# Expert loop with weights and rows fetched ahead, four banks and Gelu buffers, and an out-projection in eight banks

## The diff under test

The weights of six slots instead of four are buffered, and the first six are fetched, with the first two pairs of rows, ahead of all exponentials. All eight exponentials sit in the loop. The up product runs three slots ahead of the down product, over four banks and four Gelu buffers. The comparison of each row's choice with the experts' numbers is made in four parts, and the count over them comes after two projections instead of eight. The routing weights are computed ahead of scores(0). O, wdT and b2r move into rows of K that are no longer read, so b2r is loaded later. The out-projection uses eight banks, with the bias products first.

```diff
-    NWB = 4
+    NWB, NHID, LEAD = 6, 4, 3
+    UP = (0, 1, 5, 7)
...
-    COUNT_AT, EXP_ROW = 8, 13
-    DENSE_AT = 6
-    ATT_AT = (30, 50, 70, 91, 112, 133)
-    EXP_AT = (None, 20, 38, 58, 78, 98, 118, 142)
-    X_AT = 112
+    COUNT_AT, EXP_ROW = 2, 8
+    DENSE_AT = 40
+    ATT_AT = (42, 54, 74, 93, 113, 132)
+    EXP_AT = (14, 29, 48, 68, 87, 107, 126, 143)
+    X_AT, BEHIND = 112, 10
...
-        O = sb("O", [P, QC, D])
...
-        xT = sb("xT", [P, 2, 2 * P])
-        hid = sb("hid", [P, 2, F])
+        xT = sb("xT", [P, 3, 2 * P])
+        hid = sb("hid", [P, NHID, F])
...
+        O, wdT, b2r = K[:, 0:QC], K[:, QC:QC + NT // 4], K[:, QC + NT // 4:2 * QC + NT // 4]
...
-                if i >= 8:
-                    store_y(i - 8, got.pop(i - 8))
+                if i >= BEHIND:
+                    store_y(i - BEHIND, got.pop(i - BEHIND))
                 load_x(i, got[i])
                 if i == X_AT:
+                    sp.wait_ge(s_ready, 4)
+                    sp.dma_start(b2r, io["b2r"].rearrange("p (a d) -> p a d", a=4)).then_inc(b2_in, 16)
...
             def count():
-                pe.wait_ge(hot_ready, 1)
+                pe.wait_ge(hot_ready, NCH)
...
+            def out_bank(g):
+                return (0, 1, 2, 3, 4, 5, 7, 6)[g]
+
+            def bias_out(g):
+                for t in range(4 * g, 4 * g + 4):
+                    nc.tensor.matmul(PA[:, out_bank(g), (t % 4) * D:(t % 4 + 1) * D], wdT[:, g], b2r[:, t % 4],
+                                     start=(t % 4 == 0), stop=False, skip_group_check=True)
+
             def project_out(g):
...
-                if g >= 1:
-                    pe.wait_ge(out_added, g)
                 for t in range(4 * g, 4 * g + 4):
-                    at = PA[:, 7, (t % 4) * D:(t % 4 + 1) * D]
-                    nc.tensor.matmul(at, attT[:, t * P:(t + 1) * P], woT[:], start=True, stop=False)
-                    last = nc.tensor.matmul(at, wdT[:, g], b2r[:, t % 4], start=False, stop=True)
+                    last = nc.tensor.matmul(PA[:, out_bank(g), (t % 4) * D:(t % 4 + 1) * D],
+                                            attT[:, t * P:(t + 1) * P], woT[:],
+                                            start=False, stop=(t % 4 == 3), skip_group_check=True)
...
+            def up_ahead(j):
+                if j % 2 == 1 and (j + 3) // 2 < NPAIR:
+                    turn_in((j + 3) // 2)
+                up_product(j)
+
             turn_in(0)
-            up_product(0)
+            turn_in(1)
+            for j in range(LEAD):
+                up_ahead(j)
             pe.wait_ge(w2_in, 64)
             for j in range(NS):
-                if j % 2 == 0 and j // 2 + 1 < NPAIR:
-                    turn_in(j // 2 + 1)
-                if j + 1 < NS:
-                    up_product(j + 1)
+                if j + LEAD < NS:
+                    up_ahead(j + LEAD)
                 down_product(j)
...
+            for g in range(NT // 4 - 1):
+                bias_out(g)
             for n in range(len(ATT_AT), NQ):
                 turn_att(n)
-            for g in range(NT // 4):
+            pe.wait_ge(attT_kept, NQ)
+            for g in range(NT // 4 - 1):
                 project_out(g)
+            bias_out(NT // 4 - 1)
+            project_out(NT // 4 - 1)
...
-            exponential(0)
             act.wait_ge(table_ready, 1)
...
-            for i in range(NWB):
+            for i in range(4):
                 load_w1(i)
-            act.wait_ge(w_in, 48)
             keep_in(0)
+            for i in range(4, NWB):
+                load_w1(i)
+            keep_in(1)
+            act.wait_ge(w_in, 32)
             for j in range(NS):
                 gelu(j)
+                if j % 2 == 0 and j // 2 + 2 < NPAIR:
+                    keep_in(j // 2 + 2)
                 if j + NWB < NS:
                     load_w1(j + NWB)
-                if j % 2 == 0 and j // 2 + 1 < NPAIR:
-                    keep_in(j // 2 + 1)
-                if j % 2 == 0 and j >= 2:
-                    keep_y(j // 2 - 1)
+                if j % 2 == 0 and j >= 4:
+                    keep_y(j // 2 - 2)
...
-                return last
+                link(last)
+                some = [P, TOP, E, CH]
+                link(nc.vector.tensor_copy(bestf[:, at], besti[:, at, 0:TOP]))
+                nc.vector.tensor_tensor(hot[:, :, :, at], bc(bestf[:, at].rearrange("p t k -> p k t").unsqueeze(2), some),
+                                        bc(iota_f[:].unsqueeze(1).unsqueeze(3), some), ALU.is_equal).then_inc(hot_ready, 1)
...
+            weights()
             scores(0)
-            weights()
...
-                nc.vector.tensor_tensor(at, at, PA[:, 7], ALU.add).then_inc(out_added, 1)
+                nc.vector.tensor_tensor(at, at, PA[:, (0, 1, 2, 3, 4, 5, 7, 6)[g]], ALU.add).then_inc(out_added, 1)
```

More of the change, by code:

```diff
@@ L171, in layer0 @@
         xin = sb("xin", [P, 8, D])
-        xT = sb("xT", [P, 2, 2 * P])
-        hid = sb("hid", [P, 2, F])
+        xT = sb("xT", [P, 3, 2 * P])
+        hid = sb("hid", [P, NHID, F])
         yo = sb("yo", [P, 8, D])
-        wdT = sb("wdT", [P, NT // 4, P])
-        b2r = sb("b2r", [P, 4, D])
+        O, wdT, b2r = K[:, 0:QC], K[:, QC:QC + NT // 4], K[:, QC + NT // 4:2 * QC + NT // 4]
         b1T = sb("b1T", [P, E, FC])
@@ L216, in layer0 @@
         ones_f, iota_t, iota_ti = spare[:, 512:640], spare[:, 640:640 + NS], spare[:, 640 + NS:640 + 2 * NS].bitcast(I32)
-        r_in, wkvq_in, w_in, w2_in = sem("r_in"), sem("wkvq_in"), sem("w_in"), sem("w2_in")
+        r_in, wkvq_in, w_in, w2_in, b2_in = (sem(n) for n in ("r_in", "wkvq_in", "w_in", "w2_in", "b2_in"))
         x_in = [sem(f"x_in{q}") for q in range(NCH)]
@@ L265, in _ @@
             sp.dma_start(b1T[:], io["b1T"].rearrange("p (e c) -> p e c", e=E)).then_inc(w_in, 16)
-            sp.dma_start(b2r[:], io["b2r"].rearrange("p (a d) -> p a d", a=4)).then_inc(w_in, 16)
             sp.wait_ge(zero_ready, 1)
@@ L300, in _ @@
                                      x_d[q * CH * P:(q + 1) * CH * P].rearrange("(t p) d -> p t d", p=P)).then_inc(x_back, 16)
-            for i in range(NS - 8, NS):
+            for i in range(NS - BEHIND, NS):
                 store_y(i, got.pop(i))
@@ L304, in _ @@
                 sp.wait_ge(stored[g], NS // 8 * 32)
-            sp.wait_ge(w_in, 48)
+            sp.wait_ge(w_in, 32)
+            sp.wait_ge(b2_in, 16)
         @block.gpsimd
@@ L439, in turn_dense @@
                     for g in range(4):
-                        last = nc.tensor.transpose(PA[:, 7, g * P:(g + 1) * P],
+                        last = nc.tensor.transpose(PA[:, 6, g * P:(g + 1) * P],
                                                    dense[:, 16 * n + 4 * g:16 * n + 4 * g + 4].rearrange("p t e -> p (t e)"), ident[:])
@@ L452, in turn_att @@
                 last.then_inc(att_turned, 1)
-            def project_out(g):
-                if g == 0:
-                    pe.wait_ge(attT_kept, NQ)
-                    pe.wait_ge(w_in, 48)
-                if g >= 1:
-                    pe.wait_ge(out_added, g)
+            def out_bank(g):
[4 more added lines that the diff above has]
+                                     start=(t % 4 == 0), stop=False, skip_group_check=True)
+            def project_out(g):
                 for t in range(4 * g, 4 * g + 4):
-                    at = PA[:, 7, (t % 4) * D:(t % 4 + 1) * D]
-                    nc.tensor.matmul(at, attT[:, t * P:(t + 1) * P], woT[:], start=True, stop=False)
-                    last = nc.tensor.matmul(at, wdT[:, g], b2r[:, t % 4], start=False, stop=True)
+                    last = nc.tensor.matmul(PA[:, out_bank(g), (t % 4) * D:(t % 4 + 1) * D],
+                                            attT[:, t * P:(t + 1) * P], woT[:],
+                                            start=False, stop=(t % 4 == 3), skip_group_check=True)
                 last.then_inc(out_made, 1)
@@ L477, in up_product @@
                 pe.wait_ge(w1_loaded[j % NWB], (j // NWB + 1) * 16)
-                if j >= 2:
-                    pe.wait_ge(hid_ready, j - 1)
+                if j == 2:
+                    pe.wait_ge(dense_ready, 1)
+                if j >= len(UP):
+                    pe.wait_ge(hid_ready, j - len(UP) + 1)
                 for f in range(FC):
-                    last = nc.tensor.matmul(PA[:, j % 2, f * P:(f + 1) * P], w1s[:, j % NWB, f * P:(f + 1) * P],
-                                            xT[:, j // 2 % 2, (j % 2) * P:(j % 2 + 1) * P], start=True, stop=True)
+                    last = nc.tensor.matmul(PA[:, UP[j % len(UP)], f * P:(f + 1) * P], w1s[:, j % NWB, f * P:(f + 1) * P],
+                                            xT[:, j // 2 % 3, (j % 2) * P:(j % 2 + 1) * P], start=True, stop=True)
                 last.then_inc(up_made, 1)
@@ L491, in down_product @@
                 for f in range(FC):
```

(44 more changed lines are left out.)

## The program it belongs to

```python
xn = _layernorm(x, axis=-1)
x = x + _L0_attn_ref(xn, Wq, Wk, Wv, Wo) + _L0_ffn_ref(xn, keys, w1, b1, w2, b2, rw, rb)
...
# attention: 16 heads of 8, every token sees a window of 16
scores = jnp.einsum('bshd,bswhd->bhsw', q, kw) / jnp.sqrt(hd)
probs = jax.nn.softmax(jnp.where(valid, scores, -jnp.inf), axis=-1)
out = jnp.einsum('bhsw,bswhd->bshd', probs, vw).reshape(B, S, D) @ Wo.T
...
# experts: 4 of 16 per token
logits = -dist2 + jnp.einsum('bld,ed->ble', x, rw) + rb
topv, topi = jax.lax.top_k(logits, TOP_K)
w = jax.nn.softmax(topv, axis=-1)
hidden = jax.nn.gelu(jnp.einsum('bld,efd->blef', x, w1) + b1, approximate=False)
exp_out = jnp.einsum('blef,edf->bled', hidden, w2) + b2
fused = sum over the 4 chosen experts of w * exp_out
```

## The kernel as it stood

| | us |
|---|---|
| median of 3 runs | 1013.21 (1012.74 to 1014.09) |
| the profiled execution's own time | 1017.77 |
| its span in the profile | 1016.1 |
| busy: TensorE matmul / VectorE / ScalarE / GpSimd | 768.4 / 773.3 / 538.4 / 337.8 |
| TensorE's granted clock, mean | 0.886 of full speed |

### One profiled run, no edit

The page is one execution under the profiler, slowest core; times in us unless marked ns, Lnnn a source line. Parts: engine busy times, 40 slices in busy tenths (PEclk is TensorE's granted clock), DMA queues, the critical chain, the costliest instruction groups (busy, mean ns, idle before and its releaser), DMA issues. The chain is left out here.

```text
span 1016.1 us, 27813 instructions
## 1 busy us (share of the span) xinstructions
PE 768.4 (76%) x9153; PEld 621.7 (61%) x9153; DVE 773.3 (76%) x1362; ACT 538.4 (53%) x1603; POOL 337.8 (33%) x349
## 2 busy tenths in 40 slices
PE   4990798798989868973501489999999994766675
PEld 3870798797889868963400156666666653455554
DVE  7459999997979793425263579989998753799995
ACT  4360576767677747670001267777777752334442
POOL 4048888888740000000036645454551000000000
PEclk9995898989999879995855589999999998899996
DMA  9801576677766575730101111111110000000000
GB/s 313 330 24 55 179 216 195 202 200 198 214 185 191 154 208 143 200 106 1 34 25 45 34 31 44 30 39 32 37 37 12 4 3 1 6 15 16 12 15 21
DMA packets 90556, 96.72 MB, mean 95 GB/s; under 512 B 12658, under 2 KB 63410, under 8 KB 90418
## 3 DMA queue, kind: packets, MB, share of 16 engines
q10 hardware_dynamic: 20736, 37.76, 13.4%
q1 hardware_dynamic: 61490, 40.40, 12.9%
q0 software_dynamic: 8192, 16.79, 5.4%
HBM read 65.54 MB, written 29.36 MB: 93 GB/s over the span
## 5 line engine op out<-in xcount | busy, mean ns | idle before, releaser
L349 POOL DMA_INDIRECT slot_x<-X,slot x128 | 188.3, 1471 | 88.3 <-DVEq L739 46.6
L605 ACT ACTIVATE z_hid<-banks,z_b1T 128x128 f32<-128x128 f32 x576 | 165.2, 372 | 51.1 <-PE banks L481 47.7
L492 PE MATMUL banks<-z_w2T,z_hid 128*128 x1152 | 164.5, 288 | 32.6 <-ACT z_hid L605 31.9
L481 PE MATMUL banks<-z_xT,z_w1s 128*128 128x128 f32 x1152 | 159.0, 283 | 20.9 <-ACT z_xT L590 20.9
L492 PEld LDWEIGHTS banks<-z_w2T,z_hid 128*128 128x128 f32 x1152 | 147.1, 200 | 38.6 <-issue 37.5
L481 PEld LDWEIGHTS banks<-z_xT,z_w1s 128*128 128x128 f32 x1152 | 147.1, 200 | 21.4 <-ACT z_xT L590 21.3
L1076 POOL DMA_INDIRECT a_rows<-slot_y,slot x128 | 121.7, 951 | 56.0 <-issue 35.4
L1295 DVE TENSOR_REDUCE a_mx<-banks 128x4 f32<-128x512 f32 x128 | 79.5, 684 | 27.3 <-PE banks L1109 25.2
L834 DVE TENSOR_TENSOR XN<-z_S,z_V 128x2048 f32<-128x2048 f32 x16 | 36.0, 2288 | 69.0 <-ACT z_S L564 69.0
L1248 ACT ACTIVATE a_PT<-banks 128x512 f32<-128x512 f32 x128 | 66.1, 602 | 20.0 <-PE banks L1129 20.0
L920 POOL MEMSET c_onesb<- 128x128 bf16 x1 | 0.2, 204 | 209.1 <-POOLq L899 209.1
(11 more groups left out here) (271 smaller groups left out, 1750.4 us busy)
## 6 DMA issues: line engine op xcount, KB each, us to landing
z_w1s<-in_w1T ACTq DMA_DIRECT2D x144, 256.0 KB
slot_x<-z_yo SPq DMA_DIRECT2D x18, 512.0 KB, 9.3
z_xin<-slot_x SPq DMA_DIRECT2D x144, 64.0 KB
slot_y<-z_yo SPq DMA_DIRECT2D x144, 64.0 KB
z_w2T<-in_w2T SPq DMA_DIRECT2D x4, 1024.0 KB, 14.4
XN<-in_L_attn_x SPq DMA_DIRECT2D x4, 512.0 KB, 6.1
slot_x<-X,slot POOLq DMA_INDIRECT x128
X<-in_L_attn_x SPq DMA_DIRECT2D x4, 512.0 KB, 7.6
```

The source lines that it names most:

```text
L349: nc.gpsimd.indirect_dma_start(out=slot_x, out_offset=bass.IndirectOffsetOnAxis(ap=slot[:, t, k:k + 1].bitcast(U32), axis=0), in_=X[:, t], ...
L481: last = nc.tensor.matmul(PA[:, j % 2, f * P:(f + 1) * P], w1s[:, j % NWB, f * P:(f + 1) * P], xT[:, j // 2 % 2, (j % 2) * P:(j % 2 + 1) * ...
L492: last = nc.tensor.matmul(PA[:, 3 + u % 2, (j % 2) * D:(j % 2 + 1) * D], hid[:, j % 2, f * P:(f + 1) * P], w2T[:, bass.ds(e, 1), f * D:(f ...
L605: last = nc.scalar.activation(hid[:, j % 2, f * P:(f + 1) * P], PA[:, j % 2, f * P:(f + 1) * P], ACT.Gelu, bias=b1T[:, bass.ds(e, 1), f:f ...
```

## Timing with the edit

The edit cost 16.2% of the run time.

| | before | after |
|---|---|---|
| median | 1013.65 us (4 runs) | 1180.38 us (1174.07 to 1182.93, 4 runs) |
| ratio to before | | 1.162, 95% interval 1.156 to 1.169 |
| span of the profiled execution | 1016.1 us | 1181.2 us |
| end of the first layer in the span | 500.06 us | 663.34 us |

The kernel became 167 us slower. The first layer ends 163 us later, so nearly all of it lies there.

The account below looks back on a forecast made before the run. VectorE's attention, waiting for exponentials in the late expert loop, was taken to bound the first layer together with that loop. Gains of 60 us (attention) and 15 us (out-projection), 75 us less 2 us for DMA contention, gave 940 us, range 920 to 964.

Parts of the forecast that it names:

- I take 2.1 us for the new loop: First layer's expert loop: each slot would take 2.1 us, against 2.4 us before, over 143 slots.
- The 1.96 us of an undisturbed slot: Expert loop of the kernel before: time per slot from 435.66 to 443.51 us, read from the profile.
- keeps rows from starving the loop: First layer: the count moved ahead would start the scatter earlier, so the loop would not lack rows; no separate size.
- the loop should start near 84.5 us: First layer: weights and rows fetched ahead of step 0's exponential would start the expert loop about 20 us earlier.
- the 20 us from 450.5 to 470.4: First layer's attention end: this stretch, added to the last exponential at 390 us, puts the end near 410 us.
- I put [the out-projection] at 14 us: After first-layer attention: eight banks and earlier bias products would cut the out-projection from 29 to 14 us, 15 us gained.
- The way to slower that was named: Expert loop: DMA carrying more at once starves it to about 2.9 us a slot, kernel 1048 us; slower given 0.02.

## Review

### Why the prediction was wrong

The forecast was 940 us, 73 us faster; the kernel took 1180.38 us, 167 us slower. The main cause is the order of SyncE's queue. Raising the one constant BEHIND, which says how many loads behind a slot's store stands, from 10 to 14, with everything else of the change kept, gave 961.61 us, 219 us less than the changed kernel and 5.6% less than the kernel before, which took 1020.52 us beside it.

How the ring closes can be read from the diff alone. SyncE issues, for every slot i, first the store of an older slot's result and then the load of slot i, in program order, so the load waits for whatever the store waits for. Before, the load of pair v stood behind the store of pair v - 4 (8 slots), and ScalarE copied that result right after it had kept the rows of pair v - 2: two pairs of lead. The change moves the copy two pairs later against the keeping (keep_y(j // 2 - 2) stands behind keep_in(j // 2 + 2), where keep_y(j // 2 - 1) stood behind keep_in(j // 2 + 1)), but moves the stores only one pair back (BEHIND = 10). Now the load of pair v stands behind a copy that follows the keeping of pair v - 1. No pair can be fetched while the pair before it is being turned, and eight row buffers do not help. Each pair then costs a full turn of the ring, 7.50 us on average; SyncE stands 286.4 us at its stores (96.3 before), and TensorE waits 202.8 us for rows (16.0 before).

Point by point:

- "I take 2.1 us for the new loop" is the step that failed. From the first expert product (88.54 us) to the last exponential (628.26 us), 143 slots took 3.77 us each. The 1.96 us of an undisturbed slot, on which the 2.1 us lean, came from a stretch of the kernel before in which TensorE did not wait for rows, and were carried over to a queue order in which it waits for them at 68 of 72 pairs. Beside DMA traffic, the prediction asked of the rows only whether they had been scattered in time ("keeps rows from starving the loop"), not which instruction their loads stand behind.
- "the loop should start near 84.5 us": it started at 88.54 us, 16 us earlier than before instead of 20; it now waits for the first rows, which are turned at 85.96 and 88.06 us.
- Attention was to end 20 us after VectorE gets the last exponential ("the 20 us from 450.5 to 470.4"): 650.58 - 630.65 = 19.9 us, right. The exponentials sit at fixed slots, so a slower loop delays all eight: VectorE's waits for them rose from 69.0 to 248.2 us.
- "I put [the out-projection] at 14 us": 12.8 us, right, 17 us gained.
- The way to slower that was named, rows starved by DMA traffic at 2.9 us a slot and 1048 us, had the right symptom and the wrong cause. The starved loop moved 106 to 151 GB/s from 100 to 600 us, while the kernel with BEHIND at 14 moved 238 GB/s from 100 to 150 us, with TensorE busy for 49.49 of the 50 us. A load of 64 KB landed in 2.5 us, median.

That the rest of the forecast was sound in the main is shown by the kernel with BEHIND at 14, which gained 59 us of the 73 us forecast: its loop starts at 88.25 us and takes 2.22 us a slot up to the last exponential at 406.2 us, and its layer ends at 442.2 us, 58 us before the old one's 500.06 us. What was counted on for the start, the loop and the tail is there, but for 0.12 us a slot and 4 us at the start. How it divides among the parts of the change was not tried.

With the same order broken in the kernel before (its stores 6 slots behind instead of 8, nothing else, one run) the time rose from 1020.52 to 1174.31 us. So the loss needs neither the new buffers nor the moved exponentials.

With BEHIND at 12, which gives the loads two pairs of lead again, 45.9 us of waits for rows were left, against 16.0 us in the kernel before and 18.0 us with 14. Two of the waits are there in all three kernels: the one for the very first rows (7.0 us with 12 and 14, 4.7 before) and one at slot 112, behind whose load SyncE also fetches X again (8.2, 8.7 and 8.4 us). Without them 30.7 us are left with 12, 2.3 with 14 and 2.9 before. So 14, not 12, restores the old state. The program's order suggests why: counted in passes of two slots, the change turns a pair two passes earlier (turn_in(j // 2 + 3), through up_ahead, where turn_in(j // 2 + 1) stood) and copies a result one pass later, three passes or six slots together, and 8 + 6 = 14. That count does not tell the size of the waits, though: with the stores of the kernel before 6 slots behind, the distance in passes is the same as with 12 in the new one, and the waits there were 130.9 us. What sets the size stays open.

The Trainium skill, page "DMA: Bandwidth & Descriptors", section "Issuing engines are not separate DMA queues", says that starting transfers from several engines only saves time on the sequencer that starts them, usually small beside the transfer. It does not speak of a queue whose instructions wait, and there the place of the loads in SyncE's program was worth 219 us. Whether loads issued from another engine than the stores would do as well was not tried.

### What to carry to other kernels

When one queue issues both the stores of old results and the loads of new inputs, write down for each load which store stands ahead of it and which instruction that store waits for; the lead in iterations is the distance from there to the load's first use. Whoever turns inputs further ahead, or copies results later, must move the stores back by both together, or the prefetch buffers are there and never filled. In this profile the ring showed as engines that were half busy together, a wait for a DMA at 68 of 72 pairs, a landing time of that DMA (2.5 us) far shorter than the period (7.5 us), and a wait of the issuing queue at nearly every pair (71 of 72).

### What the runs showed of the hardware

In the changed kernel a load of 64 KB took 2.5 us from issue to landing (median; 1.7 to 4.0) although the DMA engines were only 0.38 to 0.53 busy from 100 to 600 us. The Trainium skill, page "SBUF — State Buffer", section "The DMA setup-cost knee", gives a fixed cost of roughly 2 us for any transfer; worked out by its formula, an estimate, 64 KB would take 2.15 us. The trace agrees within its spread. In this ring that latency is paid in every turn of 7.50 us.

TensorE's clock fell in a long wait, too. It had idled for 6.98 us up to 454.49 us; from 454.4 to 457 us its granted clock was 0.50 of full speed, the lower level of 1.2 GHz, and the eight products of the next slot took 1.92 us. At the next pair, before which it had idled 1.44 us, the granted clock was 1.00, the level of 2.4 GHz (461.8 to 464 us), and they took 1.06 us:

```profile
454.97 1.92 PE L487 MATMUL banks<-z_xT,z_w1s 128*128 128x128 f32 x8
...
462.07 1.06 PE L487 MATMUL banks<-z_xT,z_w1s 128*128 128x128 f32 x8
```

The granted clock was 0.86 from 100 to 150 us of the changed kernel and 1.00 in the same stretch with BEHIND at 14.
